# Layers 1 to 3: the row in PSUM, one tile of four on GpSimd, sums in two banks

**Profiler page.** How to read it: one execution, slowest core, us unless ns; L and a number is a source line. 1 busy time by engine, 2 the same in 40 slices (tenths; PEclk the granted TensorE clock), 3 DMA queues, 4 the chain that set the end, 5 groups by cost and what they waited for, 6 DMA issues and landing times.

```text
span 853.2 us, 9308 instructions
## 1 busy us (share of the span) xinstructions
PE 687.1 (81%) x3448; PEld 228.4 (27%) x3448; DVE 740.7 (87%) x671; ACT 424.3 (50%) x1109; POOL 125.7 (15%) x68
## 2 busy tenths in 40 slices
PE   3579699999988899668895888688878886898881
PEld 1323233333333223112231223122222321232221
DVE  4598856666688997899999999999999999999985
ACT  2485779889778783460047205720561156036000
POOL 2265355437370000000000000000000000000000
PEclk9989699999999899989998899889999998998996
DMA  8999699689690234113422242224222522442201
GB/s 212 194 236 243 168 227 204 157 212 181 168 242 3 99 149 146 47 55 118 179 99 99 92 155 99 98 100 148 99 99 99 175 98 74 135 161 99 74 1 28
DMA packets 27013, 112.45 MB, mean 132 GB/s; under 512 B 7376, under 2 KB 7376, under 8 KB 15568
## 3 DMA queue, kind: packets, MB, share of 16 engines
q1 hardware_dynamic: 21840, 78.21, 26.0%
q0 software_dynamic: 4608, 33.56, 20.4%
q10 hardware_dynamic: 512, 0.02, 0.0%
HBM read 127.44 MB, written 17.89 MB: 170 GB/s over the span
## 4 chain that ended last, share of the span: by engine, by line
DVE 51%; PE 10%; DVEq 5%; ACT 5%; issue 5%; ACTq 1%
DVE nat L1356 40%; PE Wp L716 4%; DVE ring L1602 3%; PE Wp L488 2%; PE Wp L719 2%; ACT ring L999 2%; ACT stg L1011 1%; DVE fst L1269 1%; DVEq L1315 1%; DVEq L1343 1%; DVEq L1268 1%; ACTq L844 1%; DVEq L1264 1%; DVE dless L1292 1%; PE accp L685 1%
## 5 line engine op out<-in xcount | busy, mean ns | idle before, releaser
L488 PE MATMUL Wp<-nat 128*64 128x512 f32 x1536 | 385.2, 637 | 94.6 <-DVE nat L1356 82.9
L1356 DVE SCALAR_TENSOR_TENSOR nat<-drow,qcol,stg 128x2048 f32<-128x2048 f32 x192 | 437.4, 2345 | 6.3 <-issue 2.6
L1602 DVE SCALAR_TENSOR_TENSOR ring<-accp,ccol,stg 128x512 f32<-128x512 f32 x256 | 172.5, 743 | 47.7 <-PE Wp L719 45.1
L488 PEld LDWEIGHTS Wp<-nat 128*64 128x64 f32 x1536 | 104.5, 144 | 370.4 <-DVE nat L1356 189.8
L999 ACT ACTIVATE ring<-ring,ycol 128x512 f32<-128x512 f32 x256 | 166.6, 726 | 41.7 <-DVE ring L1602 41.4
L716 PE MATMUL Wp<-ring,nat 128*64 128x512 f32 x512 | 132.7, 642 | 8.2 <-ACT ring L999 8.2
L801 ACT ACTIVATE numF<-Wp 128x512 f32<-128x512 f32 x12 | 6.5, 595 | 199.1 <-PE Wp L488 199.1
L398 POOL TENSOR_SCALAR nat<-nat 128x4096 uint8<-128x4096 bf16 x28 | 100.9, 3613 | 15.8 <-issue 12.5
L719 PE MATMUL Wp<-ring,nat 128*32 128x512 f32 x512 | 69.4, 614 | 0.0
L1011 ACT ACTIVATE stg<-rowp 128x1024 uint16<-128x1024 uint16 x64 | 61.8, 1019 | 8.1 <-PE rowp L671 8.1
L671 PE MATMUL rowp<-identf,nat 128*128 128x128 f32 x256 | 42.4, 312 | 16.9 <-ACT stg L1011 8.7
(11 more groups left out here) (158 smaller groups left out, 365.6 us busy)
## 6 DMA issues: line engine op xcount, KB each, us to landing
stg<-maskT SPq DMA_DIRECT2D x48, 1024.0 KB, 4.8
nat<-in_adj_dram POOLq DMA_DIRECT2D x32, 1024.0 KB, 10.9
maskT<-stg SPq DMA_DIRECT2D x8, 2048.0 KB, 14.9
drow<-rowD SPq DMA_DIRECT2D x6, 1024.0 KB, 6.9
drow<-rowD SPq DMA_DIRECT2D x1, 1536.0 KB, 6.2
ring<-n_L_gnn_entity_embs_dram SPq DMA_DIRECT2D x1, 1024.0 KB, 5.4
ring<-in_x_dram SPq DMA_DIRECT2D x1, 1024.0 KB, 11.4
out_dram<-h SPq DMA_DIRECT2D x2, 512.0 KB, 5.2
```

What stands on the lines that cost most here:

```text
L488: mm = nc.tensor.matmul(Wp[2 * (g % 2) + c // 2][a:a + F, :], values[:, b, :], T[:, n % TR, CW * c:CW * c + CW], start=(b == 0), stop=(b = ...
L1356: v.scalar_tensor_tensor(out=T[:, n % TR, :], in0=drow[:, HALF * half:HALF * half + HALF], scalar=qcol[:, par, b:b + 1], in1=mtile[n // SB ...
L1602: v.scalar_tensor_tensor(out=exps[:, n % 4, k, :], in0=accp[0][:, :], scalar=ccol[:, b:b + 1], in1=MB[s % 2][:, t, :, k], op0=ALU.max, op1 ...
```

**Starting point.**

- time, median of 3 runs: 862.93 us (860.82 to 862.93)
- the profiled execution, its time: 854.87 us
- its span: 853.2 us
- VectorE busy, share of span: 740.7 us, 87%
- TensorE busy: 687.1 us, 81%
- ScalarE busy: 424.3 us, 50%
- GpSimd busy: 125.7 us, 15%, none after 300 us
- of 500 to 580 us: VectorE, TensorE, ScalarE busy: 77.56, 63.40, 34.20 us
- granted TensorE clock there, share of full: 0.91
- end of the last of the 192 tiles: 829.2 us

**Task.**

```python
def _L1_gnn_ref(h, adj, W, a):
    Wh = h @ W
    a1, a2 = (a[:F_OUT, 0], a[F_OUT:, 0])
    e = (Wh @ a1)[:, None] + (Wh @ a2)[None, :]
    e = jax.nn.leaky_relu(e, negative_slope=ALPHA)
    scores = jnp.where(adj > 0, e, jnp.float32(NEG_INF))
    attention = jax.nn.softmax(scores, axis=1)
    h_prime = attention @ Wh
    return jax.nn.elu(h_prime)
...
x = _layernorm(x + _L0_gnn_ref(x, L0_gnn_entity_embs, adj, L0_gnn_W, L0_gnn_a), axis=-1)
x = _layernorm(x + _L1_gnn_ref(x, adj, L1_gnn_W, L1_gnn_a), axis=-1)
x = _layernorm(x + _L2_gnn_ref(x, adj, L2_gnn_a), axis=-1)
x = _layernorm(x + _L3_gnn_ref(x, adj, L3_gnn_a), axis=-1)
```

**Modification.**

`adj` > 0 is now stored as the byte 56, which read as fp8 is 1.0. The row of a pass is copied by ScalarE into four PSUM banks (`fill`), from which VectorE reads it. GpSimd makes blocks 3, 7, ..., 31 in two operations each (`larger`, `masked`), into a ring of its own. TensorE's sums lie in two PSUM banks in place of four, and the next pass waits until they are copied out. The turned sums stay in PSUM and VectorE divides them from there. The closing's operations have one SBUF operand, its scores are made from the values before the normalisation, and the values are scaled by ScalarE straight from them. Where the first and the last tile of VectorE in a pass are made, they are made in two halves. The diff, cut (most removed lines stand in the functions shown above):

```diff
-MASK = 1.0
...
-DVE_AT = ((4, 6, 9, 12, 14, 20), (5, 10, 14, 16, 18, 23), (5, 9, 13, 16, 18, 23), (5, 8, 12, 15, 18, 23))
+MASK = 56.0
...
+POOL_B = (3, 7, 11, 15, 19, 23, 27, 31)
+BIG = 3.0e38
+STAGES_AT = ((7, 8, 11, 12, 15, 17, 19), (7, 8, 11, 12, 15, 17, 19))
+FILL_AT = 6
...
-NATURAL_AT = 1
-ROWS_OUT_AT, ROWS_IN_AT = 5, 6
+NATURAL_AT = (1, 2)
+ROWS_OUT_AT, ROWS_IN_AT = 4, 5
...
+        TP = ring[:, :].rearrange("p (t i) -> p t i", t=TR)
...
+        Wall = ctx.enter_context(nc.psum_tensor("Wall", [P, RING * 512], F32))
+        Rall = ctx.enter_context(nc.psum_tensor("Rall", [P, 2 * 512], F32))
+        Wp = [Wall[:, 512 * i:512 * i + 512] for i in range(RING)]
+        rowp = [Rall[:, 512 * i:512 * i + 512] for i in range(2)]
         accp = [ps("accp0"), ps("accp1")]
+
+        Qn = Rall[:, :].rearrange("p (c x) -> p c x", c=2)
+        Qa = Rall[:, :].rearrange("p (b f) -> p b f", f=F)
+        Qw = Rall[:, 0:2 * F].rearrange("p (t f) -> p t f", f=F)
+        Qs = Rall[:, 512:640].rearrange("p (k b) -> p k b", b=HB)
...
-                nc.gpsimd.tensor_scalar(N8[k], N16[k], MASK, 0.0, ALU.min, ALU.max).then_inc(Z["binned"], 1)
+                nc.gpsimd.tensor_scalar(N8[k], N16[k], 0.0, MASK, ALU.is_gt, ALU.mult).then_inc(Z["binned"], 1)
...
+            def larger(g, b):
+                half, par = g % 2, (1 + g // 2) % 2
+                q = made(g, b)[1]
+                if b == POOL_B[0]:
+
+                    pool.wait_ge(C["rows"], 16 * (g + 1))
+                    pool.wait_ge(C["q_ready"], g // 2 * 2 + 1)
+                if b == min(m for m in POOL_B if m >= HB):
+                    pool.wait_ge(C["q_ready"], g // 2 * 2 + 2)
+                if q < TR:
+
+                    pool.wait_ge(Z["t_used"], NT * NS - TR + q + 1)
+                else:
+
+                    pool.wait_ge(C["used"], number(q - TR, POOL_B) + 1)
+                nc.gpsimd.tensor_scalar(TP[:, q % TR, :], drow[:, HALF * half:HALF * half + HALF],
+                                        qcol[:, par, b:b + 1], BIG, ALU.max, ALU.min).then_inc(C["p_max"], 1)
+
+            def masked(g, b):
+                n, q = (g * NB + b) // SB, made(g, b)[1]
+
+                pool.wait_ge(C[f"mask{n % MR}"], 16 * (n // MR + 1))
+                pool.wait_ge(C["p_max"], q + 1)
+                nc.gpsimd.tensor_tensor(TP[:, q % TR, :], TP[:, q % TR, :], mtile[n % MR][:, :, b % SB],
+                                        ALU.mult).then_inc(C["ptiles"], 1)
+
+            def fast():
+                for g in range(STEPS):
+                    larger(g, POOL_B[0])
+                    for m in range(NP):
+                        if m + 1 < NP:
+                            larger(g, POOL_B[m + 1])
+                        masked(g, POOL_B[m])
+
...
             def tile(g, b):
-                n = g * NB + b
                 values = VW[(1 + g // 2) % 2]
                 if b % HB == 0:
 
                     pe.wait_ge(C["vw_ready"], (g // 2) * 2 + 1 + b // HB)
-
-                pe.wait_ge(C["tiles"], n + 1)
+                d, q = made(g, b)
+                if b in POOL_B:
+
+                    pe.wait_ge(C["ptiles"], q + 1)
+                    t = TP[:, q % TR, :]
+                else:
+
+                    pe.wait_ge(C["tiles"], d + 1)
+                    t = T[:, d % TR, :]
                 for c in range(SB):
                     a = F * (c % 2)
-                    mm = nc.tensor.matmul(Wp[2 * (g % 2) + c // 2][a:a + F, :], values[:, b, :],
-                                          T[:, n % TR, CW * c:CW * c + CW], start=(b == 0), stop=(b == NB - 1))
+                    if b == 0 and g and a == 0:
+
+                        pe.wait_ge(C["num_ok"], 2 * g - 1 + c // 2)
+                    mm = nc.tensor.matmul(accp[c // 2][a:a + F, :], values[:, b, :],
+                                          t[:, CW * c:CW * c + CW], start=(b == 0), stop=(b == NB - 1))
                 mm.then_inc(C["used"], 1)
 
-            def natural(g):
+            def natural(g, p):
 
                 e = 1 if 1 + g // 2 == 1 else 0
-
-                pe.wait_ge(C["num_ok"], 2 * g + 2)
-                for c in range(SB):
-                    m = SB * g + c
-                    if m >= 2:
-
-                        pe.wait_ge(C["turned_ok"], m - 1)
-                    a = F * (c % 2)
+                if p == 0:
+
+                    pe.wait_ge(C["num_ok"], 2 * g + 2)
+
+                    pe.wait_ge(C["q_free"], g + 1)
+                else:
+
+                    pe.wait_ge(C["turned_ok"], 2 * g + 1)
+                for c in range(2):
+                    a = F * c
                     for k in range(SB):
-                        at = CW * (c // 2) + P * k
-                        mm = nc.tensor.matmul(accp[c % 2][:, F1 * k:F1 * k + F1],
+                        at = CW * p + P * k
+                        mm = nc.tensor.matmul(rowp[c][:, F1 * k:F1 * k + F1],
                                               numF[a:a + F, at:at + P], EF[a:a + F, e, :], start=True, stop=True)
-                    mm.then_inc(C["turned_mm"], 1)
+                mm.then_inc(C["turned_mm"], 1)
 
             def fast():
                 for g in range(STEPS):
                     for b in range(NB):
-                        if b == 0 and g < 2:
-
-                            pe.wait_ge(Z["agg_ok"], NS - 1 + g)
                         tile(g, b)
                         if g == 0 and b == 1:
                             natural0(NS - 1)
-                        if g and b == NATURAL_AT:
-                            natural(g - 1)
-                natural(STEPS - 1)
+                        if g and b in NATURAL_AT:
+                            natural(g - 1, NATURAL_AT.index(b))
+                for p in range(2):
+                    natural(STEPS - 1, p)
...
+            def fill(g):
+
+                act.wait_ge(C["rows"], 16 * (g + 1))
+                if g == 0:
+
+                    act.wait_ge(Z["agg_ok"], NS - 1)
+                for m in range(2):
+                    if g and m == 0:
+
+                        act.wait_ge(C["row_free"], g)
+                    if g and m == 1:
+
+                        act.wait_ge(C["tiles"], ND * g)
+                    at = HALF * (g % 2) + HALF // 2 * m
+                    nc.scalar.activation(Wall[:, HALF // 2 * m:HALF // 2 * m + HALF // 2],
+                                         drow[:, at:at + HALF // 2], ACT.Copy).then_inc(C["filled"], 1)
 
...
             def close(f):
                 l, half = parts(f)
                 B = slice(HB * half, HB * half + HB)
...
+                A, below = agg[:, B, 0:F], tmp[:, B, 0:F]
                 if l:
                     g = f - 2
 
                     act.wait_ge(C["used"], NB * (g + 1))
                     for b in range(2):
...
+                        nc.scalar.activation(numF[:, CW * b:CW * b + CW], accp[b][:, :],
                                              ACT.Copy).then_inc(C["num_ok"], 1)
...
                 if f == STEPS + 1:
                     return
...
                 if l == 0:
...
+
+                    act.wait_ge(Z["agg_ok"], NS)
+                    nc.scalar.activation(Qa, A, ACT.Copy).then_inc(C["lifted"], 1)
+
+                act.wait_ge(C["recips"], f + 1)
+                if OUTPUT[l] == ELU:
+                    nc.scalar.activation(below, A, ACT.Relu, scale=-1.0)
+                    act.drain()
+                    nc.scalar.activation(Qa, below, ACT.Exp, scale=-1.0)
                 else:
...
+                    nc.scalar.activation(Qa, A, ACT.Copy)
+                act.drain().then_inc(C["activated"], 1)
 
                 act.wait_ge(C["summed"], f + 1)
...
+                if l < LAYERS - 1:
+                    nc.scalar.activation(Qw, wrow[:, l + 1, :, :], ACT.Copy).then_inc(C["w_lifted"], 1)
+
+                blocks(half, lambda b: nc.scalar.activation(h[dst(l)][:, b, 0:F], agg[:, b, 0:F], ACT.Square,
                                                             bias=fst[:, 3, b], accum_out=fst[:, 4, b]))
                 act.drain()
 
                 nc.scalar.activation(fst[:, 6, B], fst[:, 4, B], ACT.Ln, scale=1.0 / F, bias=eps[:, 0:1])
                 act.drain()
+                nc.scalar.activation(Qs[:, 0, :], fst[:, 6, B], ACT.Exp, scale=-0.5)
                 nc.scalar.activation(fst[:, 7, B], fst[:, 6, B], ACT.Exp, scale=-0.5)
                 act.drain().then_inc(C["squared"], 1)
...
                 if l == LAYERS - 1:
 
+                    act.wait_ge(C["scaled"], f)
+                    normalise(f)
                     act.drain().then_inc(C["half_out"], 1)
                     return
+                column_weights(f)
+
+                act.wait_ge(C["v_ready"], f)
+                blocks(half, lambda b: nc.scalar.activation(VW[(l + 1) % 2][:, b, 0:F - 1], agg[:, b, 0:F - 1],
+                                                            ACT.Identity, scale=fst[:, 5, b], bias=fst[:, 6, b]))
```

(212 more changed lines are left out.)

144 lines of the change are left out of this document (39 added, 105 removed).

**Outcome.** Run time went up by 32.9%.

The changed kernel takes 1145.55 us (median of 4 runs, 1144.43 to 1145.73), the kernel before on the same chip 861.88 us: a ratio of 1.329 with a 95% interval of 1.326 to 1.333. The forecast of 802 us had the wrong sign.

What follows compares the result with a forecast made beforehand. VectorE was taken to bound the passes at 70 us, with TensorE as second limit; at 73 us a pass instead of 84, six passes save 60 to 65 us, giving 802 us, range 780 to 838 us.

Steps and rivals of the forecast that it cites:

- the sum: Passes of layers 1 to 3: 73 us each, 11 us less than 84; six passes save 60 to 65 us.
- The threshold operation: GpSimd's one-input operation in the passes: half of the 3.6 us that a 4,096-column one-input operation took.
- the estimated 6 to 7: GpSimd's time in us for one tile in the passes, 48 to 56 us a pass if VectorE does not delay it.
- The tail: End of the kernel after the passes: claimed to be unchanged.
- The masked product: GpSimd's product in the passes: two to three times as much as half of the 3.6 us one-input operation.
- The rival named: Masked product on GpSimd takes over 9 us; GpSimd sets passes of 88 us, kernel about 890 us; slower given 0.11.
- VectorE's full tile: VectorE's tiles in the passes: 2.35 us each, not made dearer by reading the row from PSUM.
- TensorE's 1.85 to 2.0 us a tile: TensorE in the passes, the second limit: 32 tiles at 1.85 to 2.0 us.
- Its idleness in a pass that begins a layer: TensorE in every other pass: some 12 us idle, part of it handed back to VectorE through the ring.
- GpSimd's block 15: Middle of a pass: GpSimd asks for the second half's thresholds before finishing block 15, part of TensorE's 12 us idleness.
- the values: Every other pass: block 16 needs values scaled in 16 ScalarE operations of 0.43 us, starting after block 17's tile.

**Why the prediction was wrong.**

The main cause of the 284 us is the form of GpSimd's two one-input operations, not the move of work itself. With min as the first and max as the second operation in both, the mask byte of before that goes with it, and all else as in the change, the kernel took 806.99 us; as changed it took 1145.55 us. The two forms together cost 339 us (1145.55 less 806.99), and the rest of the change saves 54 us (861.34 for the kernel before, less 806.99).

- **Layer 0 was left out of the sum.** The diff turned the mask operation on GpSimd from min and max into is_gt and mult. The prediction took no cost from it; it read the 3.6 us of that very line and used it for another operation. The new pair takes 14.0 us for the same 4,096 columns. There are 28 of them, 291 us more of GpSimd's time (28 times 10.4), and the first tile of the passes started at 545.5 us in place of 328.1. With the mask byte of before and its pair alone put back the operation took 3.6 us, that tile started at 336.6 us, 208.9 us earlier, and the kernel took 934.19 us.
- **The threshold operation was sized from a row of another pair.** The prediction halved the 3.6 us of 4,096 columns to get that of 2,048. This holds for min, then max: 1.97 us. The change has max first and min second, and that takes 7.14 us. A block came to 11.6 us instead of the estimated 6 to 7, eight blocks to 93 us instead of 48 to 56, and the pass to 93.5 us instead of 73. With only this operation's order swapped the kernel went from 1145.55 to 1023.43 us. The tail, which the prediction left unchanged, grew from 24.0 to 37.4 us behind GpSimd's late last blocks; with both operations in the quick form it was 27.0 us.
- **The masked product was sized rightly.** Two to three times the one-input operation was the estimate; it took 4.53 us, 2.3 times 1.97. The Trainium skill, GPSIMD Engine Reference, section 3.1, gives 4,497 ns for an fp32 addition of 2,048 elements with two inputs; the trace agrees, with 4,527 ns for the product of fp32 values and the mask. Section 4.1 of that page of the Trainium skill, GPSIMD Engine Reference, calls GpSimd's one-input operations roughly line-rate; the runs bear that out at most for min then max, with 0.9 to 1.0 ns a column, and not for single operations (2.6 ns) or other pairs (3.4 to 3.5 ns), and the measurement decides.
- **The rival named was the right engine, but the wrong operation and too small a price.** A GpSimd tile that sets a pass of 88 us and a kernel of 890 us was said to come from the product. It came from the threshold operation, with a pass of 93.5 us; with that operation slow and the mask operation quick, the kernel took 934 us. That layer 0 would lose as well was not among the rivals, and the range of 780 to 838 us left no room for either.
- **What held.** VectorE's full tile took 2.35 us from PSUM as it had from SBUF. TensorE's 1.85 to 2.0 us a tile, whose lower end the prediction took from no row, came to 1.93 us with both pairs in the quick form. Its idleness in a pass that begins a layer was put at 12 us; in one such pass it was 15.8 us (74.7 less 58.9 busy). There 5.99 us went to GpSimd's block 15 and 1.48 to the values, as the prediction had it, but 4.98 to a VectorE tile that comes after the closing's work, which it had not. A pass then took 74.4 us where 73 had been estimated, and the kernel 807 us where 802 had been. So one assumption failed: that GpSimd's rate does not depend on which operations the instruction has, and in what order.

Why min then max is quicker than other pairs, the runs don't show; they show that the data type, a column as scalar, or the other engines' load does not explain it. The swap of the threshold operation also moved its column from the first scalar to the second, and max then min with two constants was not run, so whether the order alone slows it, or the column in first place has a part, stays open. For the mask operation the pair and the byte were changed together.

**What to carry to other kernels.**

A row prices an instruction only in the form in which it stands: on GpSimd the same two operations in the other order cost 1.97 or 7.14 us, so when a diff touches the operations of an instruction that looks harmless (a mask byte), price that line too. Nor does a form's price carry over between engines: VectorE does is_gt and mult on 4,096 columns in 2.29 us (L1764), before and after the change, and GpSimd took 14.0 us for the same. Where an engine that had rested gets work, ask of every operation for a row of its own, and give the range the width that the missing row asks for. A run that writes the candidates side by side, one for each block, prices a dozen forms at once, and here it found the swap that, with the mask byte of before, turned 1.33 times the time before into 0.94.

**What the runs showed of the hardware that was not expected.**

While GpSimd ran a mask operation, some of VectorE's operations in SBUF were stretched. The timelines of GpSimd and of VectorE after, around 445 us, in layer 0:

```profile
431.17 56.27 POOL L425 TENSOR_SCALAR nat<-nat 128x4096 uint8<-128x4096 bf16 x4
```

```profile
445.05 14.62 DVE L1319 TENSOR_SCALAR tmp<-agg 128x1024 f32<-128x1024 f32 x1
...
476.15 9.77 DVE L1326 SCALAR_TENSOR_TENSOR agg<-agg,tmp 128x1024 f32<-128x1024 f32 x1 [0.91 <-ACTq L860]
486.01 1.23 DVE L1328 SCALAR_TENSOR_TENSOR agg<-agg,h 128x1024 f32<-128x1024 f32 x1
```

The operation like L1319 in the kernel before, with GpSimd at rest, in the chain of waits:

```profile
344.56 0.69 DVE tmp L1250
```

An operation with one fp32 input in SBUF (L1319) took 14.62 us, about as long as one of the four mask operations, each 14.0 us, against 0.69 us at rest. One with two inputs in SBUF (L1326) took 9.77 us, against 1.23 us at rest. The quick form stretches too, by less: with the mask byte of before alone put back, beside mask operations of 3.6 us, the first took 3.93 us. Two operations of three columns took 13.9 and 14.5 us, against 0.17 us with the mask byte of before. Not every operation was stretched: L1328 has two inputs in SBUF and took 1.23 us, though it ended 0.2 us before the mask operations did, by their recorded ends; and the closing's sums over 1,024 fp32 columns in SBUF (L1397) took 1.22 us in the passes, beside a GpSimd that was busy all the time. The tiles of the passes, with the row in PSUM and the mask in SBUF, stayed at 2.35 us there, and layer 0's, which read PSUM and SBUF as well, at 744 ns. The Trainium skill, GPSIMD Engine Reference, section 8, says that GpSimd shares its SBUF interfaces with VectorE, with contention for instructions in a 2-port mode or with two SBUF inputs; the trace agrees in L1326, which has two SBUF inputs; whether L1319 ran in a 2-port mode, it does not show. What VectorE's tiles would take beside a busy GpSimd with both operands in SBUF, no run here shows.
